# A mixture-of-experts stage: one more expert in flight on TensorE, and the row gathers spread differently between the scatter-adds

### Which function is being tuned?

```python
scores = jax.nn.softmax(xf @ gate_w.T, axis=-1)
vals, idx = jax.lax.top_k(scores.T, k)            # k = 4096 // 8 = 512 tokens for each expert
flat_idx = idx.T.reshape(-1)
y = layernorm(xf[flat_idx].reshape(k, n, d)) * ln_w + ln_b
h = gelu(einsum('knd,nfd->knf', y, fc1s) + b1s, approximate=True)      # 128 -> 512
out = (einsum('knf,ndf->knd', h, fc2s) + b2s) * vals.T[..., None]      # 512 -> 128
xf = xf.at[flat_idx].add(out.reshape(k * n, d))
```

### Which lines change?

TensorE's order is changed so that `hidden` runs two experts ahead of `out` where it ran one ahead, and `features` with it: in the loop `out(e)` is now preceded by `features(e + 2)` and followed by `hidden(e + 2)`. Buffers and waits stay as they are, and so do the other engines' orders, save that GpSimd's gathers between the adds are 4, 4, 3, 3, 2 instead of 4, 3, 3, 3, 3.

```diff
--- before.py
+++ after.py
@@ -520,7 +520,7 @@
 
     ROW = D + EXPERTS
     BUFFERS = 6
-    AHEAD, BETWEEN = 16, (4, 3, 3, 3, 3, 0, 0, 0)
+    AHEAD, BETWEEN = 16, (4, 4, 3, 3, 2, 0, 0, 0)
 
     def __init__(self, ctx, nc, mem, w1, b1, w2, b2, gain, shift, rows, total):
         self.mem, self.w1, self.b1, self.w2, self.b2, self.gain, self.shift = mem, w1, b1, w2, b2, gain, shift
@@ -605,12 +605,17 @@
         features(0)
         m.keep_busy(pe, m.S[0][:, 0, :], "chosen")
         hidden(0)
-        for e in range(EXPERTS):
-            if e + 1 < EXPERTS:
-                features(e + 1)
+        features(1)
+        out(0)
+        hidden(1)
+        features(2)
+        hidden(2)
+        for e in range(1, EXPERTS):
+            if e + 2 < EXPERTS:
+                features(e + 2)
             out(e)
-            if e + 1 < EXPERTS:
-                hidden(e + 1)
+            if e + 2 < EXPERTS:
+                hidden(e + 2)
 
     def act(self, act):
         m, tk, hd, rs = self.mem, self.take, self.hid, self.res
```

### What did one profiled run look like?

One profiled execution on the slowest core, in us unless ns is written; L12 is line 12 of the kernel. 1 busy time (PEld: TensorE's weight loads), 2 busy tenths in 40 slices (PEclk: granted clock), 3 DMA queues, 4 the chain that ended last, 5 costly groups with the idle time before them and its releaser, 6 DMA issues.

```text
span 3297.6 us, 52950 instructions
## 1 busy us (share of the span) xinstructions
PE 2590.8 (79%) x23038; PEld 1856.7 (56%) x23038; DVE 1697.6 (51%) x4037; ACT 994.5 (30%) x1385; POOL 355.0 (11%) x605
## 2 busy tenths in 40 slices
PE   4666468888888887796677789777897777977778
PEld 3444146777777776664555455554555555555554
DVE  5655735565656564612366531665416654166540
ACT  3333312222322232022232432324323243232432
POOL 0111100110011000064110001100001000010000
PEclk8888658999999999898899999989999899998999
DMA  2000000000000000225500000000000000000000
GB/s 83 1 1 1 2 1 1 8 8 3 6 8 8 8 2 7 95 37 98 142 1 1 1 7 0 1 1 1 7 0 1 1 1 7 0 1 1 1 1 26
DMA packets 39354, 48.14 MB, mean 15 GB/s; under 512 B 7169, under 2 KB 36369, under 8 KB 38354
## 3 DMA queue, kind: packets, MB, share of 16 engines
q1 hardware_dynamic: 33490, 40.43, 4.1%
q0 software_dynamic: 5632, 4.33, 1.0%
HBM read 31.81 MB, written 12.91 MB: 14 GB/s over the span
## 4 chain that ended last, share of the span: by engine, by line
PE 55%; DVE 30%; ACT 6%; issue 4%; POOL 3%; DMA 1%; SPq 0%; DVEq 0%; POOLq 0%; ACTq 0%
PE banks L2391 7%; PE banks L865 6%; DVE wide_area L2267 4%; PE banks L2590 4%; DVE wide_area L1745 3%; PE banks L2380 2%; PE banks L1365 2%; PE banks L2165 2%; PE banks L1330 2%; PE banks L1164 2%; DVE xs L894 2%; DVE weights L2084 2%; PE banks L1398 1%; PE banks L1672 1%; PE banks L1658 1%
## 5 line engine op out<-in xcount | busy, mean ns | idle before, releaser
L2590 PE MATMUL banks<-wA 128*128 128x128 f32 x2664 | 365.1, 290 | 4.2 <-ACT xf L926 2.1
L2590 PEld LDWEIGHTS banks<-wA 128*128 128x128 f32 x2664 | 338.4, 204 | 23.5 <-issue 16.1
L886 DVE BATCH_NORM_STATS2 stats<-banks 128x6 f32<-128x128 f32 x208 | 46.4, 286 | 388.3 <-PE banks L865 362.4
L2267 DVE TENSOR_REDUCE wide_area<-banks 128x8 f32<-128x2048 f32 x64 | 146.8, 2293 | 103.8 <-PE banks L2165 103.8
L901 POOL TENSOR_TENSOR rstd<-moments,eps 128x4 f32<-128x4 f32 x56 | 11.1, 199 | 1431.6 <-DVE moments L890 1431.6
L2248 ACT ACTIVATE weights<-banks 128x2048 f32<-128x2048 f32 x64 | 120.1, 1877 | 96.2 <-PE banks L2174 96.2
L1745 DVE TENSOR_REDUCE wide_area<-banks 128x16 f32<-128x1024 f32 x80 | 94.1, 1219 | 53.2 <-PE banks L1658 53.1
L2391 PE MATMUL banks<-wide_area,big 128*128 128x512 f32 x192 | 85.7, 593 | 0.0
L894 DVE TENSOR_SCALAR xs<-banks,moments,rstd 128x128 f32<-128x128 f32 x208 | 70.8, 403 | 27.0 <-POOL rstd L903 25.5
L2084 DVE TENSOR_TENSOR weights<-banks,wC 128x2048 f32<-128x2048 f32 x32 | 72.2, 2287 | 23.9 <-PE banks L1971 23.9
L901 POOL TENSOR_TENSOR smalls<-smalls,eps 128x4 f32<-128x4 f32 x16 | 3.2, 199 | 724.2 <-DVE smalls L890 724.2
(11 more groups left out here) (761 smaller groups left out, 6085.1 us busy)
## 6 DMA issues: line engine op xcount, KB each, us to landing
big<-in_wE SPq DMA_DIRECT2D x1, 4096.0 KB, 12.6
weights<-long_kernel SPq DMA_DIRECT2D x8, 512.0 KB, 7.9
conv<-wide_area SPq DMA_DIRECT2D x16, 256.0 KB, 2.8
wC<-in_wC SPq DMA_DIRECT2D x1, 3012.0 KB, 17.2
wC<-in_wG SPq DMA_DIRECT2D x1, 2971.0 KB, 19.4
big<-in_wT SPq DMA_DIRECT2D x1, 2560.0 KB, 11.2
x_all<-in_xT SPq DMA_DIRECT2D x1, 2048.0 KB, 10.5
total<-spread SPq DMA_DIRECT2D x8, 256.0 KB, 2.2
```

The costliest lines, as they stand in the source:

```text
L886: dve.bn_stats(m.stats[:, i, :], self.tokens(i)).then_inc(*sg.up("dve", f"stats{i}"))
L2267: return dve.tensor_reduce(m.peaks[:, k % 2, :, :].rearrange("p t (r c) -> p r t c", r=4)[:, :, :, SPARE[j]], m.bank[:, :, :].rearrange("p ...
L2590: pe.matmul(bank[:, 0:P], m.ident, m.ident, start=True, stop=True)
```

### How fast was the old version?

| | |
|---|---|
| time before, median of 3 | 3300.75 us (3299.39 to 3312.02) |
| the profiled execution | 3299.39 us, span 3297.6 us |
| whole span: PE, DVE, ACT, POOL busy | 79%, 51%, 30%, 11% |
| 1416 to 1526 us (the experts), 110 us: PE, DVE, ACT, POOL busy | 91.7, 14.6, 28.9, 82.5 us |
| granted clock in 1436 to 1472, 1474 to 1484, 1486 to 1514 us | 1.00, 0.50, 1.00 |
| 1514 to 1529 us: PE busy | 0.52 us of 15 |

### Did it help?

Run time went up by 0.92%.

The changed kernel takes 3333.57 us (3329.93 to 3344.18) against 3300.75 us (3299.39 to 3312.26): the ratio is 1.0092, with a 95% interval of 1.0077 to 1.0107, so 25 to 35 us slower. That is the side that was forecast, but 11.6 us above the forecast value and above its range.

The account below looks back on a forecast made before the run. GpSimd's queue, 11.4 us an expert, was taken to bound the experts stage; a late add(1), gathers waiting behind adds and half clock put the last add's issue at 1544.1 against 1522.45, 21.7 us more: likeliest 3322 us, range 3311 to 3331.

Parts of the forecast that it names:

- GpSimd's queue bounds the stage before: Experts stage, first to sixth scatter-add: GpSimd issues without a gap, 11.4 us an expert, against TensorE's 10.3 us.
- An extra hidden pass makes the add of expert 1 late: Start of the experts stage: add(1) starts 2.4 us later, at 1452.9, behind an extra hidden pass.
- Rows usable 2.64 us after the gather's issue: Gathers of experts 6 and 7: rows usable 2.64 us after issue, so TensorE waits for gathers queued behind adds.
- The clock: Out passes before add(4) and add(5): TensorE, idle for 10 us, returns at half clock, 1.8 us more each.
- the 18.1 us that the prediction had for everything but the clock: Experts stage: the forecast 21.7 us more without its two 1.8 us additions for half clock.
- The new spacing of the gathers: Gathers between the adds: rival that the spacing 4, 4, 3, 3, 2 is what costs; no chance given.
- The gain that was set against it: Whole kernel, if gathers land early enough: GpSimd's late gaps and TensorE's 0.34 us waits close, about 3295 us.
- the prediction's own 9.7 us from add to add: Last two adds: each 9.7 us apart because an add waits until the one before has landed.

### Why the prediction had the side and the mechanism right and the size wrong

**The cause.** The changed order makes TensorE, before the out pass of expert e, turn the rows of expert e + 2. For the out passes of experts 4 and 5 those are the rows of experts 6 and 7, whose last gather GpSimd issues behind the scatter-add of expert e - 1. So the next scatter-add starts only after add, gather, landing and out pass in a row. For that, and for the half clock that follows each wait, the experts stage (first gather to last add) grew from 106.3 to 138.2 us. With the gathers issued sooner and TensorE's new order kept, it took 111.7 us, and the kernel 3305.94 us instead of 3333.57.

**GpSimd's queue bounds the stage before: right.** Seven and a half us of adds and 3.85 us of gathers for an expert stood back to back before, against TensorE's 10.3 us. GpSimd's busy time is no longer after (355.0 us over the whole span before, 354.2 after). The loss is in gaps before its adds: 2.67, 3.62, 12.54 and 15.18 us before those of experts 1, 3, 4 and 5, where there were 0.30 us each.

**An extra hidden pass makes the add of expert 1 late: right.** 2.4 us were forecast, and counted from the first gather that add came 2.4 us later, after a gap of 2.67 us. GpSimd issued without a gap behind it until the add of expert 3, so nothing of the delay was made up.

**Rows usable 2.64 us after the gather's issue: right.** It was 2.60 us for the last gather of expert 6 and 2.69 us for that of expert 7. The Trainium skill (DMA: Bandwidth & Descriptors, "Anatomy of one DMA — SWDGE (gpsimd) path") fits a DMA issued from GpSimd with 2.0 us plus its bytes over 436e3 per us, an estimate of 2.2 us for 128 rows of 544 bytes. The trace has 0.4 to 0.5 us more, from the start of the issue to TensorE's first matmul on the rows.

**The clock: the step that failed.** The prediction added 1.8 us for half clock to each of two out passes, and none to a third. In fact each of three out passes, of experts 3, 4 and 5, ran at 1.2 GHz from end to end: 11.0 us to the first scaling against 6.12 us at full clock, 4.9 us more each. That is 14.7 us where 3.6 us were forecast. About 1.6 us of it, in the pass of expert 3, cost nothing, because GpSimd still had gathers to issue; the other 9.5 us are nearly all of the 10.2 us by which the last add was under-forecast (21.7 us later foreseen, 31.9 us measured). The adds show it step by step: counted from the first gather, and beyond the forecast, that of expert 3 came 3.3 us later, that of expert 4 another 3.2, that of expert 5 another 3.3. Two errors led there. The price was sized after the recovery behind the stage, where half clock lasted some 3 us, although the same trace had a nearer row: 1.34 us of waiting for expert 5's rows were followed by a granted clock of 0.50 from 1474 to 1484 us, and the out pass in it took some 4 us longer. And the wait for expert 5's rows in the new order, about 2 us by the prediction's own times, does not stand in it; it was 2.09 us, and half clock followed it.

That the idleness is what brings the clock down was tested: with matmuls that nothing reads in place of most of the three waits the granted clock stayed at 1.00 and the stage took 124.6 us instead of 138.2, and the kernel 3317.16 us. So 13.6 us of the 31.9 are the clock's. The other 18.3 us are the waits behind GpSimd's queue and the late add of expert 1 together, close to the 18.1 us that the prediction had for everything but the clock. A second kernel agrees: with the old order and only the gathers spaced anew, TensorE did not wait for expert 5's rows, and from 1474 to 1484 us, where the kernel before was at 0.50 after its wait of 1.34 us, the granted clock was 1.00. The Trainium skill (TensorE: Matmul & The Clock Gate, "HAM oscillation — how this bites in real kernels") describes a kernel whose every block starts cold because it waits for a DMA before it; the trace agrees, with 0.58, 0.55 and 0.59 of the full clock in the 15 to 16 us from each wait's end.

**The new spacing of the gathers: not the cause.** With the old spacing and the new order the stage took 148.4 us and the kernel 3338.98, so in the new order the new spacing helps. With the new spacing and the old order the stage took 109.9 us, 3.6 more than before, and the kernel 3307.35 us, a ratio of 1.0011 (0.9996 to 1.0027).

**The gain that was set against it: none seen.** The prediction put the kernel at about 3295 us if the rows always came in time, with TensorE's 0.34 us waits for Gelu and GpSimd's gaps of 2.6 and 2.8 us before the last two adds gone. The waits for Gelu went from the out pass of expert 1 on, but TensorE did not bound the stage. With the gathers sooner and the new order only a wait of 2.13 us for expert 5's rows was left, which delayed no add, and the stage still took 5.4 us more than before. The gaps did not close: there were four of 2.43 to 2.66 us, because an add waits until the one before has landed, as the prediction's own 9.7 us from add to add says.

### What carries over to other kernels?

Before a loop is made one step deeper, follow the thing it will ask for sooner back to the queue that issues it: if that queue also holds work that waits for the loop, the deeper loop can be slower than the shallow one, and moving the issues ahead of that work is the remedy. Here it took the loss back (3305.94 us), but brought no gain over the 3301.9 us of the kernel before. Price a wait of TensorE as the wait and the slow matmuls behind it, and size the second by the nearest row in the same loop, not by a recovery elsewhere. A queue that runs without gaps passes a delay on in full, as it did with the late add of expert 1, so list what each of its entries waits for, not only its busy time.

### What did the runs show of the hardware that was not expected?

Short waits were enough for half clock to follow: 1.34 us (before), 2.09 us (changed), 2.13 us (gathers sooner), each followed by 10 to 16 us at a mean of 0.50 to 0.58, in which TensorE was busy nearly all the time. A wait of 1.01 us for ScalarE in the changed kernel was not followed by one, the stretch from 1448 to 1468 us has 1.00; nor was one of 1.22 us for rows behind the added matmuls. Elsewhere the half clock was shorter. The kernel before waited 2.58 us for the very first rows and had 0.50 from 1422.8 to 1426 us and 0.98 from 1426 to 1429; after the idle time behind the stage it was at full clock again within about 3 us, the changed kernel after some 5. What sets how long the half clock lasts stays open: no run here separates it.
